# Output bias of the second pair moved behind the first seed, x2 stored unit by unit, two attention ends reordered

### Which function is being tuned?

```python
# _L0_conv_ref(_ln_c(x), ...)
q = einsum('oc,bchw->bohw', Wq, xc) + bq
offset = tanh(einsum('oc,bchw->bohw', Wc2, conv5x5(q))) * 5
x_sampled = grid_sample_bilinear(xc, grid + offset)
k, v = Wk x_sampled + bk, Wv x_sampled + bv + rel_bias
scores = einsum('bid,bjd->bij', q, k) * SCALE          # b is image x head
out = einsum('bij,bjd->bid', softmax(scores), v)
return out.reshape(B, H, W, C) @ Wo.T + bo
...
x = x + _L0_conv_ref(...)                              # "x2" without bo in the kernel
t = tokens(x)
# _L0_ffn_ref(_ln_t(t), W, V, gamma, beta)
Wx = batchnorm(t @ W.T)                                # mean and variance over all tokens
y = sigmoid(Wx[:, i] + y @ V.T)                        # scanned over i
x = from_tokens(t + ys)
```

### What was edited?

Three parts. In the list of steps, unit 3's mix moves one step later, to stand with its residual and behind the last projection of pair 1; in the attention of pair 1 the statistics `bn2` of pair 0 each come one place earlier, and variance, deviation and inverse come ahead of the last `turn`. SyncE stores x2 unit by unit (16 rows each), reads pair 0 back in four pieces between the stores of pair 1, and pair 1 as a whole. GpSimd adds the bias of pair 1 behind its settings of the state and after the first seed of the recurrence, not right behind pair 0's.

```diff
--- before.py
+++ after.py
@@ -109,6 +109,7 @@
     steps += [("values", 0, n) for n in range(8)]
 
     parts = [("scores", "softmax"), ("exp0",), ("exp1",), ("normalise", "turn"), (), ("mix",), ("residual",)]
+    final = parts[:5] + [(), ("mix", "residual")]
     for i in range(NG + 4):
         if i < NG:
             rows("k", NG + i)
@@ -116,18 +117,18 @@
             flush()
         for u, first in enumerate(FIRST_STEP):
             if first <= i < first + len(parts):
-                steps += [(part, u) for part in parts[i - first]]
+                steps += [(part, u) for part in (final if u == NU - 1 else parts)[i - first]]
     u = NU
-    steps += [("scores", u), ("softmax", u), ("values", 1, 0), ("values", 1, 1), ("exp0", u),
+    steps += [("scores", u), ("softmax", u), ("values", 1, 0), ("values", 1, 1), ("bn2", 0, 0), ("exp0", u),
               ("values", 1, 2), ("values", 1, 3), ("exp1", u), ("scores", u + 1), ("softmax", u + 1),
-              ("values", 1, 4), ("values", 1, 5), ("bn2", 0, 0), ("normalise", u), ("exp0", u + 1),
-              ("turn", u), ("exp1", u + 1), ("scores", u + 2), ("softmax", u + 2), ("bn2", 0, 1),
+              ("values", 1, 4), ("values", 1, 5), ("bn2", 0, 1), ("normalise", u), ("exp0", u + 1),
+              ("turn", u), ("exp1", u + 1), ("scores", u + 2), ("softmax", u + 2), ("bn2", 0, 2),
               ("mix", u), ("values", 1, 6), ("values", 1, 7), ("normalise", u + 1), ("residual", u), ("exp0", u + 2),
-              ("turn", u + 1), ("exp1", u + 2), ("scores", u + 3), ("softmax", u + 3), ("bn2", 0, 2),
+              ("turn", u + 1), ("exp1", u + 2), ("scores", u + 3), ("softmax", u + 3), ("bn2", 0, 3),
               ("mix", u + 1), ("normalise", u + 2), ("residual", u + 1), ("exp0", u + 3),
-              ("turn", u + 2), ("exp1", u + 3), ("bn2", 0, 3), ("variance2", 0),
-              ("mix", u + 2), ("normalise", u + 3), ("residual", u + 2), ("turn", u + 3), ("deviation2", 0),
-              ("inverse2", 0), ("mix", u + 3), ("residual", u + 3)]
+              ("variance2", 0), ("turn", u + 2), ("exp1", u + 3), ("deviation2", 0),
+              ("mix", u + 2), ("residual", u + 2), ("normalise", u + 3), ("inverse2", 0), ("turn", u + 3),
+              ("mix", u + 3), ("residual", u + 3)]
     steps += [("bn2", 1, part) for part in range(4)] + [("variance2", 1)]
     for g in range(8):
         rows("n", g)
@@ -369,16 +370,25 @@
                         sp.dma_start(dst, src).then_inc(quads_out[h], 16)
 
 
-            for h in range(2):
-                sp.wait_ge(y_free, 4 * (h + 1))
+            def store_unit(u):
+                h, rows = u // NU, slice(16 * (u % NU), 16 * (u % NU) + 16)
+                sp.wait_ge(y_free, u + 1)
                 for s in range(2):
-                    sp.dma_start(x2_dram[2 * h + s].rearrange("a e f -> e a f"),
-                                 xr[N * s:N * s + N, h]).then_inc(x2_out[h], 16)
-                sp.wait_ge(x2_out[h], 32)
-                if h == 0:
-                    sp.wait_ge(q_free, q_use["k", 2 * NG - 1] + 1)
+                    sp.dma_start(x2_dram[2 * h + s, rows].rearrange("a e f -> e a f"),
+                                 xr[N * s:N * s + N, h, rows]).then_inc(x2_out[h], 16)
+
+            for u in range(NU):
+                store_unit(u)
+            sp.wait_ge(x2_out[0], 32 * NU)
+            sp.wait_ge(q_free, q_use["k", 2 * NG - 1] + 1)
+            for u in range(NU):
+                e = slice(16 * u, 16 * u + 16)
                 for s in range(2):
-                    sp.dma_start(x2n[h][N * s:N * s + N], x2_dram[2 * h + s]).then_inc(x2_in[h], 16)
+                    sp.dma_start(x2n[0][N * s:N * s + N, e], x2_dram[s, :, e]).then_inc(x2_in[0], 16)
+                store_unit(NU + u)
+            sp.wait_ge(x2_out[1], 32 * NU)
+            for s in range(2):
+                sp.dma_start(x2n[1][N * s:N * s + N], x2_dram[2 + s]).then_inc(x2_in[1], 16)
             sp.wait_ge(added[1], LEN)
             for s in range(2):
                 sp.dma_start(out[2 + s], x2n[1][N * s:N * s + N]).then_inc(stored, 16)
@@ -437,7 +447,7 @@
                         to[:, k].rearrange("p q f -> p (q f)"), None, quads[h].rearrange("(t c) f -> t (c f)", c=2),
                         bass.IndirectOffsetOnAxis(idx[:, h, a:a + 1], 1)).then_inc(gathered[n], 16)
             def output_bias(h):
-                pool.wait_ge(x2_in[h], 32)
+                pool.wait_ge(x2_in[h], (32 * NU, 32)[h])
                 nc.gpsimd.tensor_tensor(x2n[h], x2n[h], bor[:].unsqueeze(1).to_broadcast([P, N, N]),
                                         ALU.add).then_inc(bo_added, 1)
 
@@ -450,13 +460,14 @@
             pool.wait_ge(late_in, 16 * N_LATE)
             pool.wait_ge(ln2_ready, 4)
             output_bias(0)
-            output_bias(1)
             product_done(pool, 15)
             for n in range(2):
                 nc.gpsimd.memset(yb[n], 0.5).then_inc(yb_set, 1)
             pool.wait_ge(yb_set, 2)
             for n in range(2):
                 nc.gpsimd.memset(yb[n][:, :, :, N:], 0.0).then_inc(yb_set, 1)
+            pool.wait_ge(seeded[0], 1)
+            output_bias(1)
             pool.wait_ge(bo_added, 2)
             for q in range(LEN):
                 pool.wait_ge(y_done[1], BURN + q + 1)
```

### Where does the old version spend its time?

How to read it: one execution, slowest core, us unless ns; L and a number is a source line. 1 busy time by engine, 2 the same in 40 slices (tenths; PEclk the granted TensorE clock), 3 DMA queues, 4 the chain that set the end, 5 groups by cost and what they waited for, 6 DMA issues and landing times. The chain is left out here.

```text
span 393.5 us, 6467 instructions
## 1 busy us (share of the span) xinstructions
PE 232.6 (59%) x2330; PEld 192.4 (49%) x2330; DVE 279.0 (71%) x688; ACT 137.4 (35%) x464; POOL 195.2 (50%) x169
## 2 busy tenths in 40 slices
PE   0090896002978857497465566968367791999700
PEld 0080785002867757396354555857254351766400
DVE  0199762998788877546566769557779898788670
ACT  0111241000332221136361634298454680466500
POOL 1005060778777877777777774000009099008900
PEclk9999999555899996879895969898656996799955
DMA  9999980339933233333333332098406770000096
GB/s 135 179 288 156 210 204 15 94 107 265 301 110 95 83 106 102 101 105 96 106 95 102 101 105 71 11 159 170 94 3 118 149 162 0 2 1 0 2 195 232
DMA packets 59103, 45.56 MB, mean 116 GB/s; under 512 B 37504, under 2 KB 53760, under 8 KB 58560
## 3 DMA queue, kind: packets, MB, share of 16 engines
q1 hardware_dynamic: 50912, 28.04, 34.7%
q0 software_dynamic: 6144, 16.79, 14.3%
q10 hardware_dynamic: 2016, 0.33, 1.1%
HBM read 28.49 MB, written 16.65 MB: 115 GB/s over the span
## 5 line engine op out<-in xcount | busy, mean ns | idle before, releaser
L436 POOL DMA_INDIRECT ring<-quads,idx x92 | 96.0, 1044 | 40.6 <-issue 27.4
L523 ACT COPY xt<-ps_t 128x512 f32<-128x512 f32 (+1 forms) x80 | 40.3, 503 | 93.4 <-PE ps_t L911 84.9
L436 POOL DMA_INDIRECT xn<-quads,idx x36 | 38.0, 1055 | 11.0 <-issue 11.0
L911 PE MATMUL ps_t<-kc,xn 128*128 128x128 f32 x100 | 19.8, 301 | 34.6 <-DVE xn L669 20.8
L860 PE MATMUL ps_q<-kvw,xt 128*128 128x128 f32 x256 | 39.2, 304 | 0.0
L860 PE MATMUL ps_q<-comb,xt 128*128 128x228 f32 x128 | 33.4, 388 | 7.6 <-DVE vpr L684 7.5
L860 PEld LDWEIGHTS ps_q<-kvw,xt 128*128 128x128 f32 x256 | 36.7, 221 | 0.1
L448 POOL TENSOR_TENSOR qt<-xr,st 128x1024 f32<-128x1024 f32 x4 | 9.3, 2356 | 53.7 <-DVE st L643 53.7
L720 DVE TENSOR_TENSOR ring<-ring,wt 128x1024 f32<-128x1024 f32 x23 | 28.0, 1219 | 10.5 <-DMA ring<-quads,idx 10.5
L911 PEld LDWEIGHTS ps_t<-kc,xn 128*128 128x128 f32 x100 | 14.1, 155 | 37.5 <-DVE xn L669 20.9
L984 PE MATMUL ps_t<-kc,xn 128*128 128x128 f32 x64 | 14.5, 388 | 27.6 <-DVE xn L753 27.6
(11 more groups left out here) (196 smaller groups left out, 564.4 us busy)
## 6 DMA issues: line engine op xcount, KB each, us to landing
quads<-xn SPq DMA_DIRECT2D x12, 512.0 KB, 8.7
xr<-in_x SPq DMA_DIRECT2D x4, 1024.0 KB, 16.1
x_dram<-xr SPq DMA_DIRECT2D x4, 1024.0 KB, 11.7
vpr<-x_dram SPq DMA_DIRECT2D x4, 1024.0 KB, 10.0
vpr<-in_rel_bias SPq DMA_DIRECT2D x1, 2048.0 KB, 7.9
out<-vpr SPq DMA_DIRECT2D x2, 1024.0 KB, 9.0
out<-vpr SPq DMA_DIRECT2D x8, 256.0 KB, 5.1
quads<-xn SPq DMA_DIRECT2D x4, 480.0 KB, 5.6
```

What stands on the lines that cost most here:

```text
L436: nc.gpsimd.indirect_dma_start(to[:, k].rearrange("p q f -> p (q f)"), None, quads[h].rearrange("(t c) f -> t (c f)", c=2), bass.IndirectO ...
L523: nc.scalar.copy(xt[:, n % 2, 0:k].rearrange("p k c -> p (k c)"), ps_t[:, t % 2, 0:k * P]).then_inc(t_free, 1)
L911: ins = nc.tensor.transpose(o[:, P * k:P * k + P], row, ident)
```

### What were the times without the change?

| | |
|---|---|
| time, median of 3 runs | 395.41 us (395.26 to 395.83) |
| time of the profiled execution | 395.35 us |
| its span | 393.5 us |
| busy: VectorE, TensorE, GpSimd, ScalarE | 279.0, 232.6, 195.2, 137.4 us |
| mean granted clock of TensorE | 0.828 |
| attention units of pair 1 | about 253 to 296 us of the span |
| input products, layer norm and batch norm | about 294 to 336 us |
| rounds of the recurrence | about 338 to 371 us |

### Did it help?

Run time went down by 3.0%.

The changed kernel takes 383.45 us (median of 4 runs, 381.88 to 384.63) against 395.34 us for the kernel before on the same chip; the ratio is 0.9704, with a 95% interval of 0.9658 to 0.9749. That is 11.7 us less by the ratio. The forecast was 386.6 us with a range of 384.0 to 389.6, so the gain is real, goes the way forecast, and is larger than the range allowed. The profiled execution took 383.13 us, its span is 381.3 us against 393.5 us.

What follows compares the result with a forecast made beforehand. The prediction took the kernel as one dependent chain from the last attention unit on, so time taken from it is time saved: 395.4 - 6.4 - 1.2 - 0.8 - 0.4 = 386.6 us, range 384.0 to 389.6.

Steps and rivals of the forecast that it cites:

- GpSimd's long add: At the batch norm, VectorE's one-column add (6.62 us) ends with GpSimd's bias stretch; moving pair 1's bias saves about 6.4 us.
- The bias under the seeds: In the recurrence, pair 1's bias (8.9 us) hides in ten rounds, a seed still takes 0.55 us; nothing counted.
- Transfers off the chain: Stores and loads of x2 lie off the dependent chain before and after the change; no term in the sum.
- The order of the steps: At the attention ends: moved mix fills a wait, about 0.8 us; earlier statistics bring only about 0.4 us to the end.
- The clock: Behind the batch norm, if TensorE's clock holds, small matmuls and first rounds give back up to 2.5 us; 1.2 counted.

### Why the forecast had the way right and the size too small

The change took 11.7 us off the kernel (383.45 against 395.34 us), where 8.8 us were forecast. Point by point:

- **Main cause: GpSimd's long add no longer holds up VectorE.** The forecast said that the one-column add of the batch norm, 6.62 us before, would fall to the 0.2 us of its neighbours once the second pair's bias was moved, for 6.4 us. It takes 0.16 us, and the stage around it is 6.46 us shorter. With the bias alone moved the kernel took 388.23 us against 394.3 us, a ratio of 0.9827, 6.8 us less (5.1 to 8.5). This is over half of the whole gain. The Trainium skill has this in "SBUF — State Buffer", section "Who interferes with whom": a VectorE instruction with two SBUF inputs contends with a GpSimd instruction that reads SBUF, and the one that comes second waits until the other is through. The traces agree: in the kernel before, the add with two SBUF inputs started 2.2 us into GpSimd's 8.80 us add and ended with it, while a copy from PSUM to SBUF just ahead of it took 0.16 us and the batch-norm aggregate 0.59 us under the same GpSimd work.

- **The bias under the seeds costs nothing.** The forecast let the moved bias run beside the seeds, the operations by which VectorE puts the scaled input product into PSUM, and counted nothing for it. Right: GpSimd's 8.88 us add ran beside seeds of 0.54 us, and with the bias alone moved the stretch of the rounds took 35.88 us against 35.95 us. The seeds read one large input from SBUF, beside scalars of one column, and write to PSUM; they were not held.

- **Transfers off the chain: the step that failed.** The forecast said "Stores and loads of x2 lie off the chain before and after". No engine waits for their data, and that was what had been read. But in the kernel before, the read of pair 0, 2 MB in two transfers, ran from 270.5 to 281.0 us, and a 16 KB packet of instructions started only at 280.3 us, on a queue that is taken to be TensorE's (19 such packets in the whole execution, and TensorE alone has thousands of instructions); TensorE stood still for 6.88 us in the middle of a mix, until 283.18 us, and the residual behind it started 2.4 us late. With the transfers alone changed the kernel took 391.62 against 394.3 us, 2.6 us less (1.8 to 3.4); with the bias alone moved and the read held back until the attention was over, it took 385.84 us, 2.4 us less than with the bias alone, and 1.1 us of the stop were left. In all seven traces with such a stop, from 0.9 to 6.9 us long, TensorE went on 2.3 to 2.9 us after that packet's start; in the changed kernel the packet started 1.5 us ahead of the mix, and there was no stop. These 2.4 to 2.6 us are nearly the whole of the 2.9 us that the forecast was short. The line was there to be found before the change: one wait of 6.9 us, put down to "issue", on an engine with unrolled code (each matmul is an instruction of its own, to be fetched). The Trainium skill, "Runtime: NRT & Kernel Launch", section "Instruction fetch mechanics", says that an engine fetches blocks of 256 instructions (16 KiB) by a DMA queue of its own while it executes, and that the cost is mostly hidden. The packets here have that size. In the three kernels without a read under way at that point 0.9 us, 1.1 us and nothing of it showed; with a read under way 5.0 to 6.9 us did, so there the cost was not hidden.

- **How a stop and its cost differ.** With the same read cut into eight transfers back to back, all else as before, the stop was still 5.02 us, but the kernel took 393.08 against 394.99 us, 2.3 us less (1.2 to 3.3). The residual could not have started sooner than 5.8 us after VectorE's maximum of the last unit's scores, as VectorE was busy until then; the shorter stop ended just about then. Stores between the pieces, as in the change, leave a gap in which the fetch falls; with the transfers alone changed that left 0.91 us of the stop, but took little more off the time (2.6 us).

- **The order of the steps.** Forecast 1.2 us (0.8 at the first attention end, where a mix leaves the place ahead of a projection, and 0.4 at the second, where statistics move into idle time). With the order alone changed the kernel took 392.91 against 394.3 us, 1.1 us less (0.2 to 2.1). By the traces the first end gives 1.3 us; behind the last residual the way to the reciprocal of pair 1 falls from 15.2 us (mean of five kernels in the old order) to 14.5 us (three in the new), 0.7 us. Right in kind, and 0.8 us too small by the traces. The changed kernel's trace gives back 0.65 us in the stage behind (15.80 us against 15.15); the two other kernels in the new order took 15.0 and 14.9 us there, so it is not the order's, and its cause is open.

- **The clock.** Forecast 1.2 us, as the eight small matmuls and the first rounds were to find TensorE's clock up when it no longer stood idle for 6.6 us. The two traces show 1.57 us there, so the number looks right, but that is luck, as the small matmuls still took 2.05 us and the clock did fall. In the kernel before it had fallen by the time the held add began, as the windows show (stretch, its length, TensorE busy, granted clock, DMA):

```profile
325.56:327.56 2.00, 1.22 (x6) 0.79 0.00 0
327.56:337.56 10.00, 3.74 (x17) 0.50 0.01 2
```

  A mean of 0.79 over 2 us that end at the lower level puts the fall at about 326.7 us (an estimate), and the add began at 326.89 us. The same windows of the changed kernel:

```profile
321.48:323.48 2.00, 1.30 (x7) 0.82 0.00 0
323.48:325.48 2.00, 2.00 (x10) 0.50 0.03 8
325.48:327.48 2.00, 2.00 (x15) 0.83 0.00 0
```

  From such windows the low stretch behind the batch norm was 13.6 us in each of the four traces with the bias in its old place, 6.4 to 7.2 us of them under the held add. It was 6.8 us in the two with the bias moved and the old order, 3.4 us in the changed kernel, and none in the changed kernel with the old transfers. The rounds took 35.4 to 36.0 us in the first six of these and 34.4 and 33.3 us in the last two. Whether moving the bias and the order together does this, or chance, is open: each kernel was traced once, and no run here shows what decides it.

The three parts, each alone, sum to 2.6 + 1.1 + 6.8 = 10.5 us against 11.7 us together (9.9 to 13.5); they add up within what was measured.

### What carries over to other kernels?

Look for an idle stretch put down to "issue" in the middle of unrolled work, and set it beside the bulk transfers of the same time: a transfer whose data nobody waits for can still hold up an engine's instructions, here for 2.6 us of the kernel's time. Cost such a stop by what could have started anyway behind it, not by its length. And when a tiny VectorE operation takes microseconds and ends exactly with a GpSimd one, move the GpSimd work beside operations that are not held, here the seeds, with one large SBUF input and PSUM as output, which still took 0.54 us beside it.

### What did the runs show of the hardware that was not expected?

With a 2 MB read from DRAM into SBUF under way, a 16 KB instruction packet started 3.5 to 5.0 us behind the start of a mix, and 0.2 to 1.5 us ahead of the same mix with none under way. The stop of TensorE was 5.4 to 6.9 us in four kernels with the read in two transfers of 1 MB, 5.0 us in one with eight of 256 KB, 0.9 us in one with four pieces spaced out, 1.1 us in one with the read held back, and none that the profile lists in the changed kernel.

TensorE's clock behaved differently behind the same pause of 1.88 us at the aggregate of the batch norm: with the changed kernel's transfers it was at the lower level for about 3.4 us (a mean of 0.82, 0.50 and 0.83 in three windows of 2 us), and with the old transfers and all else equal not at all (1.00 over 12 us). With the bias alone moved it was there for about 6.8 us.
